# An eight-layer graph and FFN stack: scatters begun inside the sort, and later layers' weights turned and quantised in a block of the first layer

### What is the reference?

```python
edge_index = jnp.stack([src, dst])
x = x + L0_gnn(_layernorm(x), edge_index, rms_w, W_down, Wl, Wr, att, W_up)   # attention over edges
x = x + L0_ffn(_layernorm(x), W_in, b_in, W_out, b_out)
x = x + L1_gnn(...); x = x + L1_ffn(...); x = x + L2_gnn(...)
x = x + L2_ffn(_layernorm(x), clip_x, clip_down, w_gate, w_up, w_down)
x = x + L3_gnn(_layernorm(x), edge_index, edge_weight, wenc, benc, wdec, bdec, conv_weight, lin_weight)
x = x + L3_ffn(...)

def L0_gnn(x, ...):            # x is also scaled by rsqrt(mean(x*x) + 1e-6) * rms_w
    x = x @ W_down             # 1024 -> 256
    xl, xr = x @ Wl, x @ Wr    # then attention over the edges, sums per dst, @ W_up

def L0_ffn(x, W_in, b_in, W_out, b_out):
    # W_in by column, W_out by row, rounded to 8 bits: scale = 127 / max|w|
    hidden = gelu(a16(x) @ q8(W_in, 0) + b_in)
    return a16(hidden) @ q8(W_out, 1) + b_out

def L2_ffn(x, ...):            # I = 352; every weight row: scale = max|w| / 127
    gate = xq @ wq(w_gate).T;  up = xq @ wq(w_up).T
    return actq(silu(gate) * up, clip_down) @ wq(w_down).T

def L3_gnn(x, ...):            # EMB = 500
    h = sigmoid(x @ wenc.T + benc)
    h2 = h @ conv_weight
    hout = segment_sum(h2[src] * edge_weight[:, None], dst) + h @ lin_weight.T
    return hout @ wdec.T + bdec
```

### What was edited?

The sort's block begins with the scatters as soon as the positions are written and the blank table is stored; 6 go there, 38 beside the norm, 29 beside the down product, 16 beside the left and right product, 46 beside a new block and 25 beside the halves. X is loaded after the blank table is issued, and not before. The new block (`EarlyWeights.prepare`) quantises the gated FFN's three weights and the first FFN's W_out and turns the gated FFN's and the convolution layer's matrices, in room that X, the norm's output and other tiles leave free, and stores them in HBM; their loads are issued beside the two products. The layers concerned load the ready matrices, and their own quantising and turning is taken out.

```diff
-SEND_CUTS = (0, 70, 110, 160, 160)
+SEND_CUTS = (0, 6, 44, 73, 89, 135, 160)
...
             def _(sp):
                 for dst, src in edge_inputs:
                     sp.dma_start(dst, src).then_inc(K.edges_in, 16)
-                sp.dma_start(K.X[:, :, :], K.x_dram.rearrange("(t p) d -> p t d", p=R)).then_inc(K.x_in, 16)
...
                 @block.gpsimd
                 def _(pool):
+                    pool.wait_ge(table_blank, 16)
+                    pool.wait_ge(pos_ready, 1)
                     beside(pool)
...
                 dve.scalar_tensor_tensor(out=pay[:, :, REC:REC + 1], in0=pos[:, :].unsqueeze(2), scalar=float(NT),
-                                         in1=tmp[:, :].unsqueeze(2), op0=ALU.mult, op1=ALU.add)
+                                         in1=tmp[:, :].unsqueeze(2), op0=ALU.mult, op1=ALU.add).then_inc(pos_ready, 1)
                 dve.drain()
...
                 sp.dma_start(table.rearrange("(p t) c -> p (t c)", p=SLOT), blank[:, :, :].rearrange("p t c -> p (t c)")
                              ).then_inc(table_blank, 16)
-                sp.wait_ge(table_blank, 16)
+                sp.dma_start(K.X[:, :, :], K.x_dram.rearrange("(t p) d -> p t d", p=R)).then_inc(K.x_in, 16)
...
+class EarlyWeights:
+    F2, FP, M, MP = 352, 88, 500, 125
+    RING_F, RING_B = 4, 8
...
+    def first_loads(self):
+        by_chunk = lambda n, p: self.I[n].rearrange("(c p) n -> p c n", p=p)
+        return [(self.w_g, by_chunk("L2_ffn_w_gate", self.FP), self.g_in), (self.enc, by_chunk("L3_gnn_wenc", self.MP), self.enc_in),
+                (self.lin, by_chunk("L3_gnn_lin_weight", self.MP), self.lin_in), (self.dec, by_chunk("L3_gnn_wdec", 128), self.dec_in),
+                (self.w_u, by_chunk("L2_ffn_w_up", self.FP), self.u_in), (self.w_d, by_chunk("L2_ffn_w_down", 128), self.d_in),
+                (self.K.f2_clips[:, 0:1], self.I["L2_ffn_clip_x"].unsqueeze(0).broadcast_to([128, 1]), self.clips_in),
+                (self.K.f2_clips[:, 1:2], self.I["L2_ffn_clip_down"].unsqueeze(0).broadcast_to([128, 1]), self.clips_in)]
+    def last_loads(self):
+        return [(self.w_out, self.I["L0_ffn_W_out"].rearrange("(c p) n -> p c n", p=128), self.out_in)]
+    @staticmethod
+    def parts(src, width):
+        return [(c, b, min(4, src.shape[1] - b)) for c in range(src.shape[2] // width) for b in range(0, src.shape[1], 4)]
+    def prepare(self, beside):
+        nc, K = self.nc, self.K
+        FP, MP = self.FP, self.MP
+        whole_g, whole_u = (self.whole[0:FP, u, :].rearrange("p (c n) -> p c n", c=4) for u in range(2))
+        whole_d = self.whole[:, 0, 0:KC * self.F2].rearrange("p (c n) -> p c n", c=KC)
+        plain = [(self.enc, 128, K.l3_w_encT, 500, self.enc_in, 16), (self.lin, MP, K.l3_linT, 500, self.lin_in, 16),
+                 (self.dec, MP, K.l3_w_decT, D, self.dec_in, 16)]
+        quantised = [(whole_g, 128, K.f2_w_gT, self.F2, self.g_ready, 1), (whole_u, 128, K.f2_w_uT, self.F2, self.u_ready, 1),
+                     (whole_d, FP, K.f2_w_dT, D, self.d_ready, 1)]
+        n_plain = sum(len(self.parts(src, cp)) for src, cp, *_ in plain)
+        turned_g = n_plain + len(self.parts(whole_g, 128))
+        with ExitStack() as st:
+            ps_f = [st.enter_context(nc.psum_tensor(f"early_psf{u}", [128, 512], F32)) for u in range(4)]
+            ps_b = [st.enter_context(nc.psum_tensor(f"early_psb{u}", [128, 1024], BF16)) for u in range(4)]
+            with nc.Block() as block:
+                @block.gpsimd
+                def _(pool):
+                    beside(pool)
+                @block.tensor
+                def _(pe):
+                    j = 0
+                    for jobs, ps, ident in ((plain, ps_f, K.ident), (quantised, ps_b, K.identb)):
+                        for src, cp, dst, width, ready, value in jobs:
+                            rp = src.shape[0]
+                            pe.wait_ge(ready, value)
+                            for c, b, n in self.parts(src, cp):
+                                if j >= 4:
+                                    pe.wait_ge(self.copied, j - 3)
+                                for q in range(n):
+                                    last = pe.transpose(ps[j % 4][0:cp, q * rp:(q + 1) * rp], src[:, b + q, c * cp:(c + 1) * cp],
+                                                        ident[0:rp, 0:rp])
+                                last.then_inc(self.turned, 1)
+                                j += 1
+                @block.scalar
+                def _(act):
+                    act.wait_ge(self.clips_in, 32)
+                    act.activation(K.f2_clips[:, :], K.f2_clips[:, :], ACT.Sigmoid)
+                    j = 0
+                    for jobs, ps, ring, stored in ((plain, ps_f, self.ring_f, self.stored_f), (quantised, ps_b, self.ring_b, self.stored_b)):
+                        slots, first = len(stored), j
+                        for src, cp, dst, width, ready, value in jobs:
+                            rp = src.shape[0]
+                            for c, b, n in self.parts(src, cp):
+                                act.wait_ge(self.turned, j + 1)
+                                i = j - first
+                                if i >= slots:
+                                    act.wait_ge(stored[i % slots], 16 * (i // slots))
+                                act.activation(ring[0:cp, i % slots, 0:n * rp], ps[j % 4][0:cp, 0:n * rp], ACT.Copy).then_inc(self.copied, 1)
+                                j += 1
+                @block.vector
+                def _(dve):
+                    def whole_rows(w, whole, m, p, loaded, ready):
+                        n = w.shape[1]
+                        dve.wait_ge(loaded, 16)
+                        quantize_rows(dve, w, m, w, self.inv[0:p, 0:n])
+                        dve.tensor_copy(whole, w).then_inc(ready, 1)
+                        return dve.tensor_scalar(m, m, 1.0 / 127, None, ALU.mult)
+                    whole_rows(self.w_g, whole_g, K.f2_m_g[:, :], FP, self.g_in, self.g_ready)
+                    dve.drain()
+                    whole_rows(self.w_u, whole_u, K.f2_m_u[:, :], FP, self.u_in, self.u_ready)
+                    dve.drain()
+                    row_max = K.f0_row_max
+                    dve.wait_ge(self.out_in, 16)
+                    dve.tensor_reduce(row_max[:, :], self.w_out, AX.X, ALU.max, apply_absolute_value=True)
+                    dve.drain()
+                    dve.tensor_scalar(row_max[:, :], row_max[:, :], 1e-8, None, ALU.max)
+                    dve.drain()
+                    divide(dve, 127.0, row_max[:, :], self.out_inv[:, :], [self.temps[:, n, :] for n in range(6)])
+                    dve.tensor_scalar(row_max[:, :], row_max[:, :], 1.0 / 127, None, ALU.mult)
+                    for c in range(4):
+                        last = dve.tensor_scalar(self.w_out[:, c, :], self.w_out[:, c, :], self.out_inv[:, c:c + 1], ROUND, ALU.mult, ALU.add)
+                    last.then_inc(self.out_ready, 1)
+                    dve.wait_ge(self.turned, turned_g)
+                    whole_rows(self.w_d, whole_d, self.m_d[:, :], 128, self.d_in, self.d_ready).then_inc(self.scales_ready, 1)
+                @block.sync
+                def _(sp):
+                    j = 0
+                    for jobs, ring, stored in ((plain, self.ring_f, self.stored_f), (quantised, self.ring_b, self.stored_b)):
+                        slots, first = len(stored), j
+                        for src, cp, dst, width, ready, value in jobs:
+                            rp = src.shape[0]
+                            for c, b, n in self.parts(src, cp):
+                                i = j - first
+                                sp.wait_ge(self.copied, j + 1)
+                                col = c * width + b * rp
+                                sp.dma_start(dst[:, col:col + n * rp], ring[0:cp, i % slots, 0:n * rp]).then_inc(stored[i % slots], 16)
+                                j += 1
+                        for u in range(slots):
+                            sp.wait_ge(stored[u], 16 * ((j - first - u + slots - 1) // slots))
+                    sp.wait_ge(self.out_ready, 1)
+                    sp.dma_start(K.f0_w_out, self.w_out.rearrange("p c n -> p (c n)")).then_inc(self.scales_out, 16)
+                    with nc.allow_non_contiguous_dma(reason="a column of scales per chunk"):
+                        sp.wait_ge(self.scales_ready, 1)
+                        sp.dma_start(K.f2_m_table.rearrange("(c p) a -> p (c a)", p=128), self.m_d[:, :]).then_inc(self.scales_out, 16)
+                    sp.wait_ge(self.scales_out, 32)
...
             part = lambda n: lambda pool: send.run(pool, SEND_CUTS[n], SEND_CUTS[n + 1])
-            normalize(nc, K, XT, "l0_norm", rms=I["L0_gnn_rms_w"], beside=part(0), prefetch=[
+            normalize(nc, K, XT, "l0_norm", rms=I["L0_gnn_rms_w"], beside=part(1), prefetch=[
```

(138 more changed lines are left out.)

5 lines of the change are left out of this document (2 added, 3 removed).

### What does the profiler show before the change?

The page is one execution under the profiler, slowest core; times in us unless marked ns, Lnnn a source line. Parts: engine busy times, 40 slices in busy tenths (PEclk is TensorE's granted clock), DMA queues, the critical chain, the costliest instruction groups (busy, mean ns, idle before and its releaser), DMA issues. The chain is left out here.

```text
span 4816.2 us, 53013 instructions
## 1 busy us (share of the span) xinstructions
PE 3416.2 (71%) x15494; PEld 2440.3 (51%) x15494; DVE 2850.0 (59%) x4872; ACT 1359.5 (28%) x2236; POOL 1328.0 (28%) x1371
## 2 busy tenths in 40 slices
PE   1417767722499999999998986689234978745883
PEld 1206656411377777777766743349222522345772
DVE  4039976666866675777789846537555157413552
ACT  1002200234222223766667821112021100113330
POOL 4746557100064531322244400000000057011101
PEclk8659967655799999999999998899665999957986
DMA  2027734200044544555545521101101057117663
GB/s 76 3 69 197 180 84 125 73 0 0 24 142 156 163 137 119 168 153 151 156 142 159 164 96 73 44 11 42 38 3 55 11 150 195 23 43 209 222 219 111
DMA packets 224033, 504.13 MB, mean 105 GB/s; under 512 B 58565, under 2 KB 72453, under 8 KB 222430
## 3 DMA queue, kind: packets, MB, share of 16 engines
q0 software_dynamic: 105936, 250.80, 19.4%
q1 hardware_dynamic: 117870, 250.46, 15.5%
HBM read 407.79 MB, written 93.12 MB: 104 GB/s over the span
## 5 line engine op out<-in xcount | busy, mean ns | idle before, releaser
L2123 PE MATMUL l_ps<-l_w_high,l_left_high 128*125 128x512 f32 x1600 | 658.6, 412 | 42.9 <-DVE l_left_low L2091 42.9
L2123 PE MATMUL l_ps<-l_w_low,l_left_high 128*125 128x512 f32 x1600 | 656.8, 411 | 0.0
L2123 PE MATMUL l_ps<-l_w_high,l_left_low 128*125 128x512 f32 x1600 | 655.4, 410 | 0.0
L2279 POOL DMA_INDIRECT l1s_g<-Y,by_dst x336 | 320.7, 954 | 585.6 <-DVE l1s_g_low L2335 517.6
L2123 PEld LDWEIGHTS l_ps<-l_w_high,l_left_high 128*125 128x125 f32 x1600 | 299.5, 187 | 127.9 <-issue 53.5
L2123 PEld LDWEIGHTS l_ps<-l_w_high,l_left_low 128*125 128x125 f32 x1600 | 299.4, 187 | 76.3 <-issue 0.8
L2123 PEld LDWEIGHTS l_ps<-l_w_low,l_left_high 128*125 128x125 f32 x1600 | 299.4, 187 | 73.7 <-issue 0.6
L2091 DVE TENSOR_TENSOR l_left_low<-l_XT,l_left_high 128x1000 fp32r<-128x1000 f32 x200 | 239.5, 1198 | 129.7 <-ACT l_left_high L2087 115.5
L2239 DVE TENSOR_SCALAR pairs_starts<-pairs_nodes,by_dst 128x250 bf16<-128x250 f16 x840 | 225.3, 302 | 138.3 <-PE pairs_ps L2215 133.0
L2083 ACT ACTIVATE l_out<-l_ps 125x512 f32<-125x512 f32 x180 | 107.2, 596 | 608.3 <-PE l_ps L2123 526.4
L2349 DVE TENSOR_TENSOR X<-X,l1s_ps 125x512 f32 x336 | 229.6, 683 | 75.6 <-PE l1s_ps L2318 47.6
(11 more groups left out here) (676 smaller groups left out, 7647.5 us busy)
## 6 DMA issues: line engine op xcount, KB each, us to landing
f_w<-in_L_ffn_w_dram SPq DMA_DIRECT2D x24, 2048.0 KB, 8.2
Y<-l_out SPq DMA_DIRECT2D x160, 250.0 KB
l_w<-in_L_gnn_weight_dram SPq DMA_DIRECT2D x128, 256.0 KB, 5.7
pairs_ends<-hot_table POOLq DMA_DIRECT2D x105, 250.0 KB, 4.8
f_results<-f_y SPq DMA_DIRECT2D x24, 500.0 KB
X<-in_x_dram SPq DMA_DIRECT2D x2, 5000.0 KB
l_gate_rows_in<-l_kept SPq DMA_DIRECT2D x10, 1000.0 KB
pair_count<-pairs_counts POOLq DMA_DIRECT2D x5, 1220.7 KB
```

The source lines that it names most:

```text
L2123: last = pe.matmul(ps[u][:, :], a, b, start=m == 0, stop=m == len(todo) - 1)
L2279: pool.indirect_dma_start(g[:, s % GR, :], None, Y[v], bass.IndirectOffsetOnAxis(ap=K.by_dst[:, j, YROW:YROW + 1], axis=0)).then_inc(gathe ...
```

### How long did it take before?

| | |
|---|---|
| median of three runs | 4822.25 us |
| the profiled execution's own time | 4818.03 us |
| span of the profile | 4816.2 us |
| busy: PE, VectorE, ScalarE, GpSimd | 71%, 59%, 28%, 28% |
| HBM read, written | 407.79 MB, 93.12 MB |
| the core's granted TensorE clock, mean | 0.845 of full speed |

### What was expected?

The prediction took GpSimd's scatters to bound the opening and weight preparation to lie on the path in three later layers: 34 + 87 + 31 + 12 = 164 us, so 4822 - 164 = 4658 us, 8 times in 10 between 4628 and 4682.

### Did it help?

Change in run time: -3.1%.

| | before | after |
|---|---|---|
| median | 4825.47 us (4816.63 to 4830.0, four runs) | 4677.1 us (4670.46 to 4682.48, four runs) |
| the profiled execution's own span | 4816.2 us | 4671.1 us |
| GpSimd: first scatter / last scatter / first attention gather | 48.9 / 300.7 / 347.6 us | 31.8 / 332.3 / 343.0 us |
| granted TensorE clock, mean | 0.845 | 0.851 |

The ratio is 0.9694, with a 95% interval of 0.9672 to 0.9716: 148 us less. The forecast was 4658 us (4628 to 4682). The scatters of the earlier trace rows read as follows after the change, in the view of one tile (min/median/max in ns, then the first and last start).

A forecast was written before the change was run, and what follows sets the result against it.

The forecast's parts named there:

- Gated FFN, forecast 87 us: Gated layer: gate, up and down preparation from about 3407 to norm's start at 3494.9 all goes; ready weights load under norm: 87 us.
- Convolution layer, forecast 31 us: Convolution layer: turning until 3743.2 goes; the encoder can start some 2 us past the norm, which ends at 3710.1: 31 us.
- First FFN, forecast 12 us: Vector chain after GELU: W_out's reduction (4.4 us), a division of about 5 us and four scalings of 0.7 go: 12 us.
- Opening, forecast 34 us: Opening, bound by GpSimd's 160 scatters: 39 us from earlier start and overlap with the halves, less 5 us overrun: net 34.
- 3 us for each further change of blocks: Opening: three more block changes at about 3 us each, added to the scatter stream's end near 283 us.
- 5 us of overrun for the early block: New block: 50 us vector work, last turns and W_out's 2 MB store against 69 to 73 us of scatters: 5 us overrun.
- 39 us had been forecast: Opening before overrun: scatters start 18 us sooner and the halves' split lies beside the last 25; gain 39 us.
- the forecast's new end of the opening, 298 us: Opening: stream ends near 31 + 252 = 283 us; three block changes and 6 us of reading the table back give 298.
- The way to a loss: New block's 44 small stores land late, block lasts over 300 us, overrun exceeds 164 us: about 4890 us; slower 0.02.

### Why was the prediction right or wrong?

**The main cause.** The kernel got 148 us faster (4825.47 to 4677.1 us, ratio 0.9694) because three later layers no longer prepare weights on the path, which is worth 130 us. That part alone, with the opening of the old kernel, measured 4708.94 us against 4818.52, 110 us less; it delayed the first attention gather by 27 us. The new opening alone measured 4780.12 us, 38 less. Together they leave the opening 4.6 us shorter: the earlier scatters about pay for the early block. Between the two traces it is 87 us in the gated FFN, 31 in the convolution layer and 12 at the end of the first FFN's up product.

**Gated FFN, forecast 87 us: right.** The forecast took the whole stretch from the first weight load to the norm's statistics, 3407 to 3494.9 us. Now the statistics start at 3388.64 us, 0.3 us after the layer before, and the gain grows from 19.8 to 106.6 us over the layer. The loads of the ready weights held nothing up.

**Convolution layer, forecast 31 us: right.** The encoder's first product starts at 3605.76 us, 2.8 us after the last norm row is written. The gain grows from 107.1 to 137.8 us.

**First FFN, forecast 12 us: right.** Quantising W_out took 12.8 us of VectorE before (1218.2 to 1231.0). It is replaced by 0.56 us of waiting for the maximum over partitions, so 12.2 us are gone. The whole layer gained 13.8.

**Opening, forecast 34 us: wrong, it gave 4.6.** The forecast counted the scatters on at their old spacing from the earlier start, with 3 us for each further change of blocks and 5 us of overrun for the early block. The earlier start was right: 31.8 in place of 48.9 us. With the new order of the opening and no early block, the first attention gather came at 313.5 us, against 347.6 before, so that part is worth 34.1 us (4780.12 against 4818.52 us in all). The step that failed is the one that let the scatters run at their old pace beside the early block. The block costs GpSimd, which sets the end of the opening, 29.5 of those 34.1 us. Its vector work ended at 244.9 us and its last transfers landed at 269.0, before the scatters beside it ended at 280.7: the block did not overrun its scatters, it slowed them.

What slows them was found in three pieces. In the sum of 29.5 us, 9.1 are SP's issues and the loads at the end of the down product, 3.4 the one more change of blocks, 11.3 the pause at the store of single scales, beyond the 2.4 us of a quiet one, and 5.7 scatters stretched by vector work.

- A store of 1024 single scales, 4 KB in all. GpSimd issued nothing for 13.7 us, though from 262 to 270 us no packet ran on any queue; it went on 1.5 us after the store had landed. With the same 4 KB stored as 128 pieces of 32 bytes the pause was 4.3 us and the first gather 9.4 us sooner. The Trainium skill, page "DMA: Bandwidth & Descriptors", section "Rules for kernel authors", says that a transfer whose last dimension isn't contiguous becomes one descriptor per element. The traces agree: 1281 packets on SP's queue from 252 to 262 us, against 288. What the remaining 4.3 us wait for stays open.
- SP's issues. The early loads are 9.4 MB, and an issue took up to 25.07 us while earlier ones were on their way. GpSimd was through with its share of the block at 153.2 us and waited 12.85 us for the next block. With two loads of 512 bytes moved to the next block, SP was done at 150.2 us and the wait was 8.06 us; without any early loads it is 3.70. So 4.8 us are SP's issues, shown by one run, and what 4.4 us wait for beside the loads stays open.
- Vector instructions. A scatter of 1.19 us took 2.84 beside a cast of 2.48 us in the early block. Eight vector instructions added where VectorE had been idle stretched six scatters by 11.7 us, with nearly the same transfers (157 and 152 GB/s). In the whole early block the stretch is 5.7 us. The same happens in the last block, in which VectorE splits the left and right rows into halves: there 25 scatters take 48 us, where 25 quiet steps of 1.49 us are 37. With the new opening and no early block they take 49 us, so this loss is that opening's own.

The second mis-sized term is in that opening itself: before any overrun 39 us had been forecast for it, and alone, with one change of blocks fewer than forecast, it gave 34.1. From its first to its last scatter it took 19.1 us more than the kernel before. The scatters beside the halves cost 12.1, for which the forecast had nothing. Four changes of blocks took 5.9, 5.0, 3.7 and 4.5 us where two had taken 4.5 and 2.5, so 12.0 more, where 3 had been given to each further one. Fewer pauses and stretches elsewhere gave 5 back. A slip on the other side hides part of this: the forecast's new end of the opening, 298 us with the table read back, was set against the end of the halves in the old kernel, 337.4 us, though its first gather came 10.2 us after that. In the changed kernel it comes 9.6 us after the end of the last scatter, where 6 had been forecast. That is 6.6 us in the forecast's favour.

The Trainium skill, page "SBUF — State Buffer", section "SBUF: two separate sides", says that VectorE and GpSimd share a pair of ports that one of them holds for a whole instruction, when VectorE runs a two-port copy, or has two inputs in SBUF while GpSimd's instruction reads SBUF. The kernel's scatters take their indices from SBUF, so by that rule casts, copies and additions should hold them up and reductions should not. The trace agrees: scatters that began beside the two reductions of 2.82 us in the halves took 1.19 us, and beside the additions and subtractions 2.43 to 2.88. Beside the scalings of single tiles, of 0.8 us each or less, they took 1.19 to 1.55. The size differs. The page, in its part "A bandwidth-pool intuition that's wrong (but worth ruling out)", has the blocked transfer end some 115 ns after the vector instruction. Here a scatter beside a run of additions ended 1.05 us after the one that it overlapped (127.06 + 2.53 = 129.59, VectorE done at 128.54), and this measurement decides.

**The total.** Forecast 4658 us, measured 4677.1, inside the range of 4628 to 4682. The opening's shortfall of 29 us is partly hidden by 11 us that belong to none of the forecast terms: single stages between and behind them gained or lost up to 7 us each. Of these, 4 us came between the first gather and the first FFN; 5 came there with the new opening alone and 7 with the early block alone, so either part brings them by itself. Their cause stays open. Without these 11 us the time would have been about 4688 us, outside the range, so the number held partly by luck.

**The way to a loss** that the forecast named, each of the 44 small stores landing as late as the blank table's (41.7 us), didn't come about. The blank table's own store now lands in 4.2 us with X behind it, and the plain matrices' stores held their ring up for at most 4.0 us at a time, the quantised ones' once for 9.6.

### What carries over to other kernels?

Work that a later layer does on the path is worth its whole stretch when it moves beside a stage bound by another engine, and such a stretch could be read from the timeline to about a microsecond three times here. What it costs where it goes must be priced on the engine that bounds that stage. Here this was GpSimd, and even "idle" VectorE and a 4 KB store took its time: give such a stage reductions before copies and two-input instructions, store small vectors in contiguous rows, and issue loads early enough that SP isn't the last to leave the block.

### What did the runs show of the hardware that was not expected?

- A 4 KB store in 1024 pieces issued right behind a 2 MB store took 15.3 us to land and stretched the 2 MB store itself to 11.2 us, where it took 7.1 with the 4 KB in 128 pieces.
- In one block SP's issue of a single load lasted 25.07 us, and even a load of 512 bytes took 7.61 us to issue behind 9.4 MB.
- Beside four casts in a row (9.46 us) one scatter took 3.46 and the next 4.50 us, and from the second of four additions on there was one scatter of 2.53 us for each addition of 2.82.
- GpSimd's long pause stood before the 129th scatter in every kernel with the early block (13.7, 12.1, 4.3, 11.7 and 12.8 us), in blocks that began between 188 and 204 us. The stores lie at the same distance from the block's start in all of them, so this doesn't tell a count of instructions from the stores. GpSimd went on 1.3 to 1.7 us after the scales' store had landed in all five, and no packet of an instruction queue ran in any of these pauses.
